# State-space layer of a fused four-layer kernel: convolution, state input, read-out and output products by channel halves

## What was changed

Convolution half 0 goes to `ps_A`, half 1 to `ps_Z`, each with its own semaphore count, so that each half is activated by itself. The gate product's halves go to the second halves of the same two banks, half 0 before the state input and half 1 behind it; the gate activation becomes two instructions. The read-out's halves go to `ps_Y` and `ps_U`, the product with the gate is made in two instructions, and the output product takes channel half 0 for both token tiles first, then half 1.

```diff
 # ScalarE
 if live(a):
-    wait(act, s_p, a)
     wait(act, s_u, a, ago=1)
     for h in range(2):
-        last = nc.scalar.activation(xs[:, h, :], ps_A[:, N * h:N * h + N], ACT.Silu, bias=cb[:, h:h + 1])
-    last.then_inc(s_silu, 1)
+        wait(act, s_p, a, n=h + 1, per=2)
+        nc.scalar.activation(xs[:, h, :], (ps_A, ps_Z)[h][:, 0:N], ACT.Silu, bias=cb[:, h:h + 1]).then_inc(s_silu, 1)
...
-    wait(act, s_z, a)
-    wait(act, s_yz, a, ago=1)
-    nc.scalar.activation(zs[:, :, :].rearrange("p a b -> p (a b)"), ps_Z[:, :], ACT.Silu).then_inc(s_zs, 1)
+    wait(act, s_yz, a, n=2, per=2, ago=1)
+    for h in range(2):
+        wait(act, s_z, a, n=h + 1, per=2)
+        last = nc.scalar.activation(zs[:, h, :], (ps_A, ps_Z)[h][:, N:2 * N], ACT.Silu)
+    last.then_inc(s_zs, 1)
 # VectorE
 if live(b):
-    wait(dve, s_yp, b)
     wait(dve, s_zs, b)
     wait(dve, s_o, b, ago=1)
-    nc.vector.tensor_tensor(yz[:, :, :].rearrange("p a b -> p (a b)"), ps_Y[:, :],
-                            zs[:, :, :].rearrange("p a b -> p (a b)"), ALU.mult).then_inc(s_yz, 1)
+    for h in range(2):
+        wait(dve, s_yp, b, n=h + 1, per=2)
+        nc.vector.tensor_tensor(yz[:, h, :], (ps_Y, ps_U)[h][:, 0:N], zs[:, h, :], ALU.mult).then_inc(s_yz, 1)
 # TensorE
+def gate_half(a, h):
+    wait(pe, s_silu, a, n=h + 1, per=2)
+    product((ps_A, ps_Z)[h][:, N:2 * N], lambda part: wmix[:, part, DC, P * h:P * h + P],
+            lambda part: xnT[:, part, DC:]).then_inc(s_z, 1)
...
     for h in range(2):
-        last = nc.tensor.matmul(ps_Y[:, N * h:N * h + N], wc[:, P * h:P * h + P], hs[:, :], start=True, stop=True)
-    last.then_inc(s_yp, 1)
+        nc.tensor.matmul((ps_Y, ps_U)[h][:, 0:N], wc[:, P * h:P * h + P], hs[:, :], start=True, stop=True).then_inc(s_yp, 1)
...
-    wait(pe, s_yz, b)
     wait(pe, s_us, a, ago=1)
-    for t in range(2):
-        for h in range(2):
+    for h in range(2):
+        wait(pe, s_yz, b, n=h + 1, per=2)
+        for t in range(2):
             last = nc.tensor.matmul(ps_M[:, P * t:P * t + P], yz[:, h, P * t:P * t + P], wout[:, h, :],
-                                    start=(h == 0), stop=(h == 1))
+                                    start=(h == 0 and t == 0), stop=(h == 1), skip_group_check=True)
     last.then_inc(s_o, 1)
...
-    for h in range(2):
-
+    for h, to in enumerate((ps_A, ps_Z)):
+        if h == 1:
+            wait(pe, s_h, c, n=2, per=2)
         for delay in range(DC):
-            last = product(ps_A[:, N * h:N * h + N], ...
+            last = product(to[:, 0:N], ...
-    last.then_inc(s_p, 1)
-    wait(pe, s_h, c, n=2, per=2)
-    for h in range(2):
-        last = product(ps_Z[:, N * h:N * h + N], lambda part: wmix[:, part, DC, P * h:P * h + P],
-                       lambda part: xnT[:, part, DC:])
-    last.then_inc(s_z, 1)
+        last.then_inc(s_p, 1)
+    gate_half(a, 0)
...
-    wait(pe, s_silu, a)
     wait(pe, s_x4, b)
     for h in range(2):
+        wait(pe, s_silu, a, n=h + 1, per=2)
         last = nc.tensor.matmul(ps_M[0:DS, 0:N], wb[:, h, :], xs[:, h, :], start=(h == 0), stop=(h == 1))
     last.then_inc(s_u, 1)
+    gate_half(a, 1)
```

More of the change, by code:

```diff
@@ L1775, in body @@
                     wait(act, s_xp, a)
-                    wait(act, s_z, a, ago=1)
+                    wait(act, s_z, a, n=2, per=2, ago=1)
                     nc.scalar.activation(xnT[:, 0, DC:], ps_H[:, 0:N], ACT.Copy).then_inc(s_xT, 1)
@@ L1911, in body @@
                     wait(dve, s_xT, a)
-                    wait(dve, s_z, a, ago=1)
+                    wait(dve, s_z, a, n=2, per=2, ago=1)
                     nc.vector.tensor_tensor(xnT[:, 1, DC:], ps_H[:, 0:N], xnT[:, 0, DC:].bitcast(F32), ALU.subtract).then_inc(s_low, 1)
@@ L1957, in body @@
                     wait(dve, s_us, a)
-                    wait(dve, s_yp, a, ago=1)
+                    wait(dve, s_yp, a, n=2, per=2, ago=1)
                     nc.vector.tensor_tensor_scan(hs[0:DS, :], decay[:, :], us[:, :], 0.0, ALU.mult, ALU.add).then_inc(s_scan, 1)
@@ L2025, in body @@
                     wait(pe, s_scan, b)
+                    if b.m is None and b.off == 0:
+                        pe.wait_ge(s_lh, 6)
                     wait(pe, s_hT, d, n=2, per=2, ago=1)
                     for h in range(2):
-                        last = nc.tensor.matmul(ps_Y[:, N * h:N * h + N], wc[:, P * h:P * h + P], hs[:, :], start=True, stop=True)
-                    last.then_inc(s_yp, 1)
+                        nc.tensor.matmul((ps_Y, ps_U)[h][:, 0:N], wc[:, P * h:P * h + P], hs[:, :], start=True, stop=True).then_inc(s_yp, 1)
                 if live(c):
@@ L2059, in body @@
                         else:
-                            wait(pe, s_silu, a, ago=1)
+                            wait(pe, s_silu, a, n=2, per=2, ago=1)
                             wait(pe, s_zs, a, ago=1)
@@ L2072, in body @@
                         else:
-                            wait(pe, s_yz, b)
+                            wait(pe, s_yz, b, n=2, per=2)
                             wait(pe, s_hT, d, n=2, per=2, ago=1)
@@ L2083, in body @@
                     wait(pe, s_sg, c, n=2, per=2)
-                    for h in range(2):
+                    for h, to in enumerate((ps_A, ps_Z)):
+                        if h == 1:
+                            wait(pe, s_h, c, n=2, per=2)
                         for delay in range(DC):
-                            last = product(ps_A[:, N * h:N * h + N], lambda part: wmix[:, part, DC - 1 - delay, P * h:P * h + P],
+                            last = product(to[:, 0:N], lambda part: wmix[:, part, DC - 1 - delay, P * h:P * h + P],
                                            lambda part: xnT[:, part, DC - delay:DC - delay + N], start=(delay == 0), stop=(delay == DC - 1))
-                    last.then_inc(s_p, 1)
-                    wait(pe, s_h, c, n=2, per=2)
-                    for h in range(2):
-                        last = product(ps_Z[:, N * h:N * h + N], lambda part: wmix[:, part, DC, P * h:P * h + P],
-                                       lambda part: xnT[:, part, DC:])
-                    last.then_inc(s_z, 1)
+                        last.then_inc(s_p, 1)
+                    gate_half(a, 0)
                     if a.m is None and a.off == 0:
```

## What the kernel has to compute

```python
def _L1_attn_ref(x, w_in, conv_w, conv_b, w_B, w_C, w_out):
    xp, z = jnp.split(x @ w_in, 2, axis=-1)            # 2 x 256 channels
    xc = silu(causal_conv(xp, conv_w, taps=4) + conv_b)
    def step(h, xt):                                   # 16 states
        h = h * 0.9 + 0.1 * (xt @ w_B)                 # state input
        return (h, h @ w_C)                            # read-out
    _, ys = lax.scan(step, h0, xc)
    return (ys * silu(z)) @ w_out                      # output product

def _L1_ffn_ref(x, w_gate, w_up, w_down):              # fp4 = quantise and back, blocks of 16
    h = silu(fp4(x) @ fp4(w_gate).T) * (fp4(x) @ fp4(w_up).T)
    return fp4(h) @ fp4(w_down).T
...
x = x + _L1_attn_ref(_layernorm(x), ...)
x = x + _L1_ffn_ref(_layernorm(x), ...)
```

## The kernel as it stood

| | value |
|---|---|
| median of 3 | 603.46 us |
| profiled execution | 603.12 us, span 601.4 us |
| TensorE busy | 538.2 us (89%) |
| VectorE busy | 447.6 us (74%) |
| ScalarE busy | 316.3 us (53%) |
| GpSimd busy | 341.4 us (57%) |
| 400 to 560 us: TensorE, VectorE, ScalarE busy | 149.30, 144.66, 87.44 of 160 us |
| 400 to 560 us: granted TensorE clock | 0.99 |

### Profiler output for the unedited kernel

One profiled execution on the slowest core, in us unless ns is written; L12 is line 12 of the kernel. 1 busy time (PEld: TensorE's weight loads), 2 busy tenths in 40 slices (PEclk: granted clock), 3 DMA queues, 4 the chain that ended last, 5 costly groups with the idle time before them and its releaser, 6 DMA issues. The chain is left out here.

```text
span 601.4 us, 15193 instructions
## 1 busy us (share of the span) xinstructions
PE 538.2 (89%) x4517; PEld 441.0 (73%) x4518; DVE 447.6 (74%) x1179; ACT 316.3 (53%) x899; POOL 341.4 (57%) x514
## 2 busy tenths in 40 slices
PE   1699999999999898988999997998999999999965
PEld 1567677767767577777989986777788787887754
DVE  2789898999988449944674343478999899998873
ACT  2366676766666554315656642355545555556432
POOL 5478777777777522237873105556667776763231
PEclk9999999999999999999999998998999999999976
DMA  7001100100110164005222211100111111110000
GB/s 210 25 21 37 36 29 31 48 26 26 41 37 27 56 189 119 1 27 153 72 61 53 40 30 31 19 10 9 28 28 18 17 22 30 18 17 9 10 19 17
DMA packets 35193, 25.55 MB, mean 42 GB/s; under 512 B 4752, under 2 KB 31568, under 8 KB 35152
## 3 DMA queue, kind: packets, MB, share of 16 engines
q1 hardware_dynamic: 29264, 20.32, 11.3%
q0 software_dynamic: 5888, 4.72, 5.0%
HBM read 14.09 MB, written 6.75 MB: 35 GB/s over the span
## 5 line engine op out<-in xcount | busy, mean ns | idle before, releaser
L1149 PE MATMUL a_ps_a<-a_qx,a_kt 32*128 32x512 f32 x512 | 67.3, 613 | 1.2 <-DMA a_qx<-a_qs 1.2
L1702 POOL DMA_INDIRECT x<-yg_dram,pos x32 | 56.8, 1776 | 11.1 <-issue 11.1
L1316 POOL TENSOR_TENSOR d_hq<-d_fh_v,d_fh_scale 128x352 f32<-128x352 f32 x32 | 27.9, 889 | 59.6 <-DVE d_fh_v L1342 59.6
L442 POOL TENSOR_SCALAR_AFFINE_SELECT a_at<-a_at 128x512 f32<-128x512 f32 x80 | 50.6, 651 | 12.7 <-ACT a_at L523 12.7
L199 POOL DMA_INDIRECT rows<-xn_dram,slot_token x40 | 40.1, 1003 | 26.1 <-ACT c_rows L1468 11.9
L523 ACT ACTIVATE a_at<-a_ps_a 128x512 f32<-128x512 f32 x80 | 44.5, 599 | 9.7 <-PE a_ps_a L1149 8.1
L1511 DVE TENSOR_TENSOR c_hid<-c_act,c_ps 128x352 f32<-128x352 f32 x39 | 20.2, 519 | 35.9 <-ACT c_act L1454 34.7
L1149 PEld LDWEIGHTS a_ps_a<-a_qx,a_kt 32*128 32x128 f32 x512 | 31.3, 184 | 16.5 <-issue 15.9
L207 PE MATMUL d_ps_A<-d_xnT,wmix 128*128 128x256 f32 x128 | 37.1, 290 | 0.6 <-ACT d_silu L1784 0.6
L715 DVE TENSOR_TENSOR a_at<-a_ps_a,mask 128x512 f32<-128x512 f32 x48 | 32.8, 685 | 4.5 <-PE a_ps_a L1149 3.6
L208 PE MATMUL d_ps_A<-d_xnT,wmix 128*128 128x256 f32 x128 | 36.1, 282 | 0.0
(11 more groups left out here) (347 smaller groups left out, 1755.6 us busy)
## 6 DMA issues: line engine op xcount, KB each, us to landing
a_qx<-a_qs SPq DMA_DIRECT2D x64, 64.0 KB, 1.9
a_at<-in_L_ffn_w_eDF_dram SPq DMA_DIRECT2D x16, 176.0 KB, 3.3
yg_dram<-c_y SPq DMA_DIRECT2D x19, 128.0 KB, 1.9
xn_dram<-a_xn2s SPq DMA_DIRECT2D x16, 128.0 KB, 1.8
out_dram<-x SPq DMA_DIRECT2D x16, 128.0 KB, 1.9
w<-in_L_ffn_w_eFD_dram SPq DMA_DIRECT2D x2, 512.0 KB, 5.0
x<-in_L_attn_x_dram SPq DMA_DIRECT2D x1, 768.0 KB, 5.8
rows<-xn_dram,slot_token POOLq DMA_INDIRECT x40
```

Of the source, the lines that this page charges most:

```text
L442: nc.gpsimd.affine_select(at[:, t, r, :, :], at[:, t, r, :, :], pattern=[[0, 4], [1, P]], compare_op=ALU.is_ge, fill=0.0, base=0, channel_ ...
L1149: last = nc.tensor.matmul(ps_a[:, r, :, :], kt[rows, b.par, c_, tile(t)], qx[rows, b.par, :, c_, tile(t)], start=(c_ == 0), stop=(c_ == 1))
L1702: nc.gpsimd.indirect_dma_start(out=x[:, t, :], out_offset=None, in_=g["yg_dram"][:, :], in_offset=bass.IndirectOffsetOnAxis(ap=g["pos"][:, ...
```

## Timing with the edit

The kernel now needs 0.9% more time.

The changed kernel takes 609.88 us (median of 11 runs), the kernel before 604.07 us in the same measurement: 1.009 times as long, interval 1.0065 to 1.0116. It is slower by 0.9%.

What follows compares the result with a forecast made beforehand. It took a chain of waits mostly through TensorE, about 12.3 us a sequence, as the bound. Gains of 0 to 0.1 us in each of 16 sequences plus perhaps 1 us at the ends, about 2 us, gave 601.5 us, range 595 to 606.

Steps and rivals of the forecast that it cites:

- the term for the second gate half: Last phase's loop: second gate half behind the state input at 493.20, seen by ScalarE at 493.52, activated by 493.89 against 493.81.
- The prediction's own way to slower: Scan delayed 0.3 us in each of 16 sequences, VectorE's split product adds 0.1: about 609 us; slower by over 0.5% 0.18.
- a gain of about 1 us from the first and last sequences: Ends of the last phase's loop, where fewer stages overlap: perhaps 1 us gained, within about 2 us in all.
- the waits that the change aims at: On TensorE: state input waits 0.21 us for the activated convolution, output product 0.43 us for the gating.
- the part of the gain from the output product: Output product, waiting 0.43 us for the gating, waits about 0.3 us less when made in halves.
- 0.9 us a step: State input about 0.6 us earlier and output product about 0.3 us less wait, if all reached the end; little expected to.

## Afterwards

### Why the prediction was wrong

It said 601.5 us, at most 606, with the scan unmoved or 0.1 us later; the kernel took 609.88 us.

**The main cause** is the order of ScalarE's queue; it lengthens every full step by 0.36 us. The change makes the second gate half behind the state input, but ScalarE activates it ahead of the magnitudes of the quantised input and of the state input's copy. The scan stands behind both, so it waits for a product that it does not read. Moving that one activation behind the copy, with TensorE's program untouched, took the changed kernel from 609.88 to 598.52 us and its step from 12.70 to 11.90 us (before: 12.35 us). Of the 5.8 us measured, ten full steps carry 3.6 in the traces. A second loss lies in the filling of the pipeline, told below, and that move leaves it nearly as it is: from first to second scan 13.38 us, 13.77 in the changed kernel and 10.66 before.

The Trainium skill says on its page "PSUM — Partial Sum Buffer", section "Engine vs sequencer instructions": "ScalarE/VectorE/GpSimdE queues are strict FIFO." The trace agrees: ScalarE stands idle for 0.57 us ahead of the gate activation, while the magnitudes behind it have had their input on VectorE since 499.94 us (a 0.42 us instruction that started at 499.52) and start only at 501.37.

**The step that failed: the term for the second gate half.** The prediction named this very path, and priced it 0.08 us later than before. From the start of the last convolution matmul to the activation of the second gate half it counted 0.12 to the next matmul + 0.36 gate half + 0.97 state input + 0.24 to the last of three matmuls + 0.32 until ScalarE sees it = 2.01 us. Measured in one step: 0.22 + 0.55 + 0.97 + 0.34 + 0.32 = 2.40 us. The first gate half waits for an activation that begins late: the activation began at 498.40, the last matmul of its half of the convolution at 497.26, and between them ScalarE normalised another tile, for which it had stood idle for 0.92 us until GpSimd's part of it was there. And I had taken the 0.12 us cadence of an unbroken row of matmuls, while the first matmul of each gate half took 0.22 us until the next one started, and the last of the first half 0.21 us until the state input. Against that, the activation of a half hands on after 0.28 us and not 0.37. The magnitudes thus come 2.68 us after that matmul instead of 2.30: 0.38 us later, and the step is 0.36 us longer. The state input itself came 0.44 us earlier, not 0.6. The prediction's own way to slower, a scan 0.3 us later in each of 16 sequences and 0.1 us more for VectorE's split product, at 609 us, had the wait right; slower by over 0.5% got a chance of 0.18. That its time fits as well is partly luck: the scan is 0.37 us later, VectorE's busy time did not grow (447.5 us against 447.6), and the filling, which this way did not count, makes up the rest.

**The filling was forecast with the wrong sign.** I expected a gain of about 1 us from the first and last sequences. The draining (from the fourteenth scan on) gave 1.1 us, but the filling (first to fourth scan) lost 2.2 us: TensorE waits 1.49 us for the bank of the second read-out half and 1.64 us for the first half's activation, neither of which it did before. Each part of the change alone shows its share: from first to second scan before took 10.66 us, with the read-out part alone 11.48, with the convolution part alone 12.96, with both 13.77. In the profile of before one later interval of the filling ran at a mean granted clock of 0.76 (407 to 414 us; behind a wait of 1.57 us for the scan four read-out matmuls took 2.04 us there, 1.12 us in a later step; so part of it lay at the lower of the clock's two levels) and took 13.50 us against 12.47 after at 1.00. These two traces thus show the filling's loss about 1 us too small, by an estimate from that interval; how often the kernel before runs so is not shown.

**What held:** the waits that the change aims at went away, and the part of the gain from the output product did not reach the end. With the halves of read-out and output product alone the kernel took 604.08 us against 604.2 us before; TensorE's saved wait became a wait for GpSimd's rows (4.0 us in nine steps instead of 2.1).

**What was too gloomy:** I held that of 0.9 us a step nearly nothing could arrive, since VectorE's chain follows the scan and the scan stays. It comes no earlier only because of ScalarE's order: with that one activation moved the magnitudes come 1.73 us after the last convolution matmul (before 2.30), and the step is 0.45 us below that of before. The 0.9 us would also have been some 14 us in 16 sequences, not the 12 us that I gave; the forecast does not use that figure.

### What to carry to other kernels

When a product moves behind another on one engine, move its consumer behind the other's consumer on the engine that reads both; otherwise everything behind it in that queue pays for the split. For a product cut out of an unbroken row of matmuls, price the broken row (0.22 us to the second matmul here, not 0.12) and ask when its activation can start, given what stands ahead of it in the queue. Look at the filling of a pipeline by itself: a bank taken over from another stage can cost time there even if it is free in every later step.

### What was not expected of the hardware

The matmuls of an unbroken row of products start 0.12 us apart; behind the state input's matmuls the first of the gate half stood 0.22 us before the second (500.43, 500.65), and so did the first behind TensorE's short wait (498.91, 499.13). The six matmuls of the gate product, cut into two rows of three, thus cost about 0.1 us more at the start of each row.
